# Three narrow attentions: the first iteration's stacked queries by selecting products on TensorE instead of twelve transfers, with the first steps in another order

## The chip, the cores and the metric

One Trainium2 chip, one of its cores. The metric is the time of one execution on the device in microseconds; lower is better. The whole program is one launch.

## The reference, cut to what matters

The program is four layers of a cross-attention and a feed-forward each, on x of 16 x 256 x 128 and a context of 16 x 64 x 128, all in float32. The change touches only the attentions of layers 1, 2 and 3, which have 16 heads of 8 columns. Layer 2's is:

```python
def _L2_xattn_ref(q, k, v, mask, wq, wk, wv, wo, bo):
    N, Lq, _ = q.shape
    Lk = k.shape[1]
    qh = (q @ wq).reshape(N, Lq, HEAD, HEAD_DIM)
    kh = (k @ wk).reshape(N, Lk, HEAD, HEAD_DIM)
    vh = (v @ wv).reshape(N, Lk, HEAD, HEAD_DIM)
    scores = jnp.einsum('nqha,nkha->nhqk', qh, kh)
    scores = jnp.where(mask == 0, jnp.float32(-10000000000.0), scores)
    attn = jax.nn.softmax(scores / math.sqrt(HEAD_DIM), axis=-1)
    out = jnp.einsum('nhqk,nkha->nqha', attn, vh).reshape(N, Lq, D_MODEL)
    return out @ wo + bo

x = x + _L2_xattn_ref(_layernorm(x), ctx, ctx, mask, ...)
```

Layer 1 has no projections of queries, keys and values and no mask. Layer 3 has biases on all of them and no mask.

## The kernel before, in words

`narrow_attention` (line 614) handles one such attention in one block. x lies in SBUF as 32 tiles of 128 rows. An iteration j takes 4 tiles (512 query rows, two batches); there are 8 iterations and 16 batches. The opening, that is all that stands ahead of the loop over batches in each engine's program, is written out by hand; each engine works through its own list and waits on semaphores.

**Layer norm.** VectorE makes statistics (`front_ln`, lines 158 to 174), GpSimd the reciprocal deviation (`layernorm_pool`, line 188), VectorE the normalised tile xn (`front_xn`, line 180). GpSimd then adds the output bias to x (`add_bias`, line 701).

**Queries.** TensorE transposes xn into psF (`front_x`, 824), ScalarE copies it to xT (723), TensorE multiplies by wq (`front_q`, 831; layer 1 skips the copy and the product), ScalarE writes the high part qh (733), VectorE the low part ql (1028). High and low parts are float32 rounded to the format of a single pass of TensorE, so that high*high + high*low + low*high gives nearly full precision.

**Stacks.** Of the 128 rows of qh and ql, each of 4 groups g owns 32. The stack xs of group g holds in its 96 rows high, high and low. SP's queue builds it with three transfers of 32 x 512 for each group, twelve for each iteration (`stack`, line 680). Rows 96 to 127 hold row maxima, written later.

**Keys.** TensorE multiplies the context by wk in two halves (`keys`, 819) into psY, ScalarE writes kh (716), VectorE kl (1019). For each iteration TensorE spreads kh and kl with the selecting matrix sel (`front_k`, eight small products, 841), and ScalarE writes ks in four steps (753). Rows 96 to 127 of ks are constants: the transfer of kmax lands in probs, and ScalarE copies it to the four places of ks (`maxima_off`, 780).

**Scores.** For each batch b, four steps h: TensorE makes a score product (`scores`, 850 for the mask and 856), VectorE its row maxima (`largest`, 1036). TensorE transposes the maxima (`max_T`, 872), ScalarE writes them into xs (`max_rows`, 761), TensorE makes the transposed, shifted scores (`scores_T`, 880 and 883), ScalarE the exponentials (772). Then follow the products with the values, the sums, the reciprocal and the output projection.

`keep_busy(n)` (line 910) issues n products of 128 x 512 into psV whose result nobody reads. There are 48 in each opening. The transfers of iteration 1 read high and low queries from a piece of probs (`q_parts`), so the exponentials of batch 1 wait for them as well.

Of the kernel before, what the change touches and what calls it, by code (L numbers as in the profile page):

```python
# [17 lines left out]
P = 128  # L18
# [51 lines left out]
class Program:  # L70
# [26 lines left out]
    "ones_row", "hidden_down", "w3_scales", "w3_steps", "var_half", "rstd_half", "nb_ready", "xn_act", "xn_dve", "scale_ready", "x_scaled",  # L97
# [516 lines left out]
def narrow_attention(pr, x_sb, common, dram, layer, wt, ahead):  # L614
# [8 lines left out]
    with ExitStack() as ctx:  # L623
# [24 lines left out]
        psP = ctx.enter_context(nc.psum_tensor(f"psP_a{layer}", [P, T4], F32))  # L648
        block = ctx.enter_context(nc.Block())
# [10 lines left out]
        def wait_stacked(eng, j, half):  # L660
            eng.wait_ge(stacked(j, half).sem, stacked(j, half).at(96 * (j // 2 + 1)))

        @block.sync
        def _(sp):
# [19 lines left out]
            for j in range(ITERS):  # L684
                stack(j)
                if j == 1:
                    ahead.start(pr, sp)
                if masked and j + 1 < ITERS:
                    load_mask(j + 1)

        @block.gpsimd
        def _(pool):
# [10 lines left out]

            for j in range(ITERS):
                layernorm_pool(pr, pool, j + 1, w)
                add_bias(j)
# [6 lines left out]
        def _(act):  # L713
# [11 lines left out]
            def front_q(j):  # L725
# [4 lines left out]
                if j >= 2:  # L730
                    for half in range(2):
                        wait_stacked(act, j - 1 if j > 2 else 0, half)
# [41 lines left out]
            for k in range(2):  # L774
                keys_high(k)
# [3 lines left out]
            def maxima_off(q, b):  # L779
                nc.scalar.activation(ks[MAXROW:P, q, b, :, :], probs[MAXROW:P, 0, :, 0, :], ACT.Copy)\  # L780
                    .then_inc(s("kmax_ready").sem, 1)
            front_x(0)
            front_q(0)
            front_k(0, range(4))
            front_x(1)
            act.wait_ge(s("kmax").sem, s("kmax").at(16))
            maxima_off(0, 0)
# [3 lines left out]
            for n in range(1, 4):  # L791
                maxima_off(n // 2, n % 2)
# [22 lines left out]
        def _(pe):  # L815
# [91 lines left out]
            def keep_busy(n):  # L907

                for _ in range(n):
                    nc.tensor.matmul(psV[:], sel[:, 0, :], sel[:, 0:4, :], start=True, stop=True)  # L910
            keep_busy(4)
            for k in range(2):
                keys(k)
            keep_busy(6)
            if layer == 3:
                pe.wait_ge(s("bv_ready").sem, s("bv_ready").at(1))
                nc.tensor.matmul(psP[:, 0:P], xT[:, 0:P], wo, start=True, stop=True).then_inc(s("bv_proj").sem, 1)
            front_x(0)
            keep_busy(3)
            front_q(0)  # L920
            pe.wait_ge(s("k_split").sem, s("k_split").at(2))
# [3 lines left out]
            keep_busy(4)  # L925
            pe.wait_ge(s("q_split").sem, s("q_split").at(1))
            front_x(1)
            keep_busy(3)
            front_q(1)
            pe.wait_ge(s("k_ready").sem, s("k_ready").at(4))  # L930
            front_k(1)
            keep_busy(6)
            stacks(0, 0)
            scores(0, 0)
            pe.wait_ge(s("q_split").sem, s("q_split").at(2))
            front_v(0)
            keep_busy(8)
            stacks(0, 1)
            scores(0, 1)
            scores(0, 2)  # L940
            keep_busy(2)
            scores(0, 3)
            keep_busy(6)
            max_T(0)
            keep_busy(6)
# [46 lines left out]
        def _(dve):  # L992
# [29 lines left out]
            def front_q(j):  # L1022
                dve.wait_ge(s("q_ready").sem, s("q_ready").at(j + 1))
                if j >= 2:
                    for half in range(2):
                        wait_stacked(dve, j - 1 if j > 2 else 0, half)
# [21 lines left out]
            def add(b):  # L1048
# [3 lines left out]
                nc.vector.tensor_tensor(xc, xc, psT[:, 0:ST].rearrange("p (c d) -> p c d", c=2), ALU.add).then_inc(s("x_added").sem, 1)  # L1052
            front_ln(0)
            keys_low(0)
            front_xn(0)
            keys_low(1)
            if layer == 3:
                dve.wait_ge(s("bv_proj").sem, s("bv_proj").at(1))
                nc.vector.tensor_tensor(bo[:], bo[:], psP[:, 0:P], ALU.add).then_inc(s("bv_ready").sem, 1)
            front_ln(1)  # L1060
            front_q(0)
# [1713 lines left out]
```

## Time and profile before

| what | us |
|---|---|
| median of 3 runs | 1671.5 (1663.54 to 1672.15) |
| the profiled execution's own time | 1665.9 |
| its span | 1663.8 |
| opening of layer 1, start to first transposed score product | 284.1 to 308.5 |
| opening of layer 2 | 704.7 to 728.9 |
| opening of layer 3 | 1347.4 to 1370.9 |
| busy: TensorE, VectorE, ScalarE, GpSimd | 1469.7, 1202.9, 876.4, 178.6 |

The span runs from the first to the last instruction. The busy shares are averages over eight blocks with different limits, so a stage is read from its own rows. PE is TensorE, DVE VectorE, ACT ScalarE, POOL GpSimd, SPq the queue of SyncE that issues transfers.

### The profile page before, as it was taken

The numbers are of one execution on the slowest core, as the hardware profiler recorded it, in microseconds if no ns is written. First come the engines' busy times: TensorE is split into PE (matmuls) and PEld (weight loads), VectorE is DVE, ScalarE is ACT, GpSimd is POOL, SyncE is SP. The second block draws the span as 40 slices with busy tenths as digits, with TensorE's granted clock in tenths as the row PEclk, the third lists the DMA queues.
The fourth block names the chain that finished last, engine by engine and source line by source line (L and its number), as shares of the span: only waits on it lengthen the run. The fifth ranks groups of instructions, "written<-read, shape, count | busy, mean of one in ns | idle before, by whom it ended". The sixth has DMA issues, their size and how long they took to land. (4 is left out here: it accounts for less than half of the span.)

```text
span 1663.8 us, 24219 instructions
## 1 busy us (share of the span) xinstructions
PE 1469.7 (88%) x8197; PEld 1038.3 (62%) x8197; DVE 1202.9 (72%) x2586; ACT 876.4 (53%) x1614; POOL 178.6 (11%) x172
## 2 busy tenths in 40 slices
PE   6999989788699999989979999999999988979307
PEld 5777775566466666566747867666766656645106
DVE  3888876697577767568856576867686568877896
ACT  2666644677366666466732333333333238747893
POOL 3111011112000000021510000000000011130000
PEclk9999999999799999999989999999999999989758
DMA  5000000421112211152202332543344412200001
GB/s 180 2 1 1 0 1 5 118 58 39 58 58 77 96 57 58 63 171 67 65 7 103 130 150 106 199 174 137 116 185 178 152 43 58 56 17 1 0 0 51
DMA packets 37902, 126.20 MB, mean 76 GB/s; under 512 B 10270, under 2 KB 13598, under 8 KB 26783
## 3 DMA queue, kind: packets, MB, share of 16 engines
q1 hardware_dynamic: 37790, 124.78, 21.6%
q8 instruction: 63, 1.03, 0.3%
q14 instruction: 49, 0.39, 0.1%
HBM read 103.38 MB, written 2.49 MB: 64 GB/s over the span
## 5 line engine op out<-in xcount | busy, mean ns | idle before, releaser
L1036 DVE TENSOR_REDUCE mP_a<-psY_a 128x8 f32<-128x512 f32 x192 | 125.0, 685 | 56.4 <-PE psY_a L856 55.7
L1864 ACT ACTIVATE xsh_f<-xs_f 128x512 fp32r<-128x512 f32 x128 | 79.9, 631 | 159.9 <-DVE xs_f L2109 159.2
L772 ACT ACTIVATE probs_a<-psX_a 128x512 f32<-128x512 f32 x192 | 113.3, 597 | 54.7 <-PE psX_a L883 52.8
L1621 DVE SCALAR_TENSOR_TENSOR g_f<-psU_f,cols_f1w,t_f 128x512 f32<-128x512 f32 (+1 forms) x104 | 77.9, 749 | 61.1 <-ACT t_f L1437 59.3
L1975 PE MATMUL psX_f<-xs_f,wo_f2w 128*128 128x512 f32 x256 | 119.6, 598 | 2.1 <-DVE xs_f L2109 1.5
L883 PE MATMUL psX_a<-xs_a,ks_a 128*128 128x256 f32 x384 | 95.6, 330 | 4.4 <-ACT xs_a L761 4.4
L1437 ACT ACTIVATE t_f<-psU_f,cols_f1w 128x512 f32<-128x512 f32 (+1 forms) x104 | 71.2, 685 | 52.8 <-PE psU_f L1507 52.1
L1522 PE MATMUL psO_f<-h_f,w_f1w 128*128 128x512 f32 x192 | 98.4, 595 | 0.4 <-DVE h_f L1633 0.4
L1043 DVE RECIPROCAL heads_a<-psV_a 128x256 f32<-128x256 f32 x48 | 84.1, 1752 | 17.8 <-PE psV_a L896 17.8
L856 PE MATMUL psY_a<-ks_a,xs_a 96*128 96x256 f32 x384 | 89.7, 333 | 5.0 <-issue 2.4
L2113 DVE TENSOR_TENSOR xsl_f<-xs_f,xsh_f 128x512 fp32r<-128x512 f32 x128 | 87.7, 685 | 7.7 <-ACT xsh_f L1864 6.3
L2343 PE MATMUL ps_f<-sel 128*128 128x512 f32 x76 | 24.4, 473 | 72.4 <-DVE gt_f L2570 72.4
L1507 PE MATMUL psU_f<-xh_f,w3l_f1w 128*128 128x512 f32 (+1 forms) x104 | 75.4, 725 | 6.0 <-DVE g_f L1621 5.8
L761 ACT ACTIVATE xs_a<-psT_a 32x512 fp32r<-32x512 f32 x96 | 51.5, 583 | 50.9 <-PE psT_a L872 50.9
L856 PEld LDWEIGHTS psY_a<-ks_a,xs_a 96*128 96x128 f32 x384 | 62.9, 194 | 22.6 <-issue 8.5
L883 PEld LDWEIGHTS psX_a<-xs_a,ks_a 128*128 128x128 f32 x384 | 64.8, 193 | 15.1 <-ACT xs_a L761 9.4
L1975 PEld LDWEIGHTS psX_f<-xs_f,wo_f2w 128*128 128x128 f32 x256 | 44.2, 190 | 47.1 <-issue 30.5
L188 POOL TENSOR_TENSOR rstd_f<-vareps_f,mhalf 128x4 f32<-128x4 f32 x16 | 18.0, 1128 | 510.2 <-DVE vareps_f L174 510.2
L1633 DVE TENSOR_TENSOR h_f<-act_h_f,spread_f 128x512 f32<-128x512 f32 x88 | 60.1, 683 | 10.9 <-ACT act_h_f L1446 8.3
L2343 PEld LDWEIGHTS ps_f<-sel 128*128 128x128 f32 x76 | 16.7, 232 | 76.6 <-issue 73.2
L474 PE MATMUL psC_a<-vhat_a,pT_a 128*128 128x128 f32 x512 | 63.5, 278 | 0.5 <-DVE x_sb L551 0.5
L474 PEld LDWEIGHTS psC_a<-vhat_a,pT_a 128*128 128x128 f32 x512 | 61.5, 195 | 1.3 <-issue 0.6
(437 smaller groups left out, 3932.2 us busy)
## 6 DMA issues: line engine op xcount, KB each, us to landing
spread_f<-f_routes SPq DMA_DIRECT2D x16, 1024.0 KB, 5.5
wq_f2w<-f_routes SPq DMA_DIRECT2D x16, 1024.0 KB, 4.7
wk_f2w<-f_routes SPq DMA_DIRECT2D x16, 1024.0 KB, 4.6
wv_f2w<-f_routes SPq DMA_DIRECT2D x16, 1024.0 KB, 4.6
ring_f2w<-f_routes SPq DMA_DIRECT2D x16, 1024.0 KB, 4.7
xs_a<-qh_a SPq DMA_DIRECT2D x168, 64.0 KB, 2.0
xs_a<-ql_a SPq DMA_DIRECT2D x84, 64.0 KB, 2.0
xs_a<-probs_a SPq DMA_DIRECT2D x36, 64.0 KB, 2.0
```

Source lines behind the costliest of these rows:

```text
L474: ins = nc.tensor.matmul(psC[:, 0:P], pT[:, g % 2, k * P:(k + 1) * P], vhat[:, g // TPI % 2, g % TPI // 2, k, :], start=k == 0, stop=k == ...
L772: nc.scalar.activation(probs[:, b % 2, g, :, :], psX[g % 2][:].rearrange("p (e t) -> p e t", e=2), ACT.Exp, scale=float(dv) ** -0.5).then_ ...
L856: ins = nc.tensor.matmul(psY[h % 2][:, e * GK:(e + 1) * GK], xs[0:MAXROW, j % 2, g, t:t + P], ks[0:MAXROW, j % 2, p, g, :], start=not mask ...
L883: ins = nc.tensor.matmul(psX[g % 2][:, e * ST:(e + 1) * ST], ks[:, j % 2, p, g, e * P:(e + 1) * P], xs[:, j % 2, g, p * ST:(p + 1) * ST], ...
L1036: nc.vector.tensor_reduce(mP[:, b % 2, h // 2, col:col + 8], psY[h % 2][:].rearrange("p (h k) -> p h k", h=8), axis=AX.X, op=ALU.max).then ...
L1043: nc.vector.reciprocal(heads[:, b % 2, :], psV[:, ST:2 * ST]).then_inc(s("sums_inverted").sem, 1)
L1507: ins = nc.tensor.matmul(psU[g % 2][r, half, :], wt_part[:, cs], x_part[:, q, :], start=m == 0, stop=m == 2)
L1522: nc.tensor.matmul(psO[:], w2[r, k, :], rhs, start=k == 0, stop=k == CH - 1).then_inc(s("hidden_down").sem, 1)
L1621: nc.vector.scalar_tensor_tensor(g_[r, g % 2, :], psU[g % 2][r, 0, :], cols[r, k:k + 1], t3[r, g % 2, :], ALU.add, ALU.mult).then_inc(s("h ...
L1864: nc.scalar.activation(xsh[:, e % RING, :], xs[:, e % RING, :], ACT.Copy).then_inc(s("x_high").sem, 1)
L1975: nc.tensor.matmul(psX[:], wo[:, e, :], xs[:, e % RING, :], start=e == 0, stop=e == E - 1)\
L2113: nc.vector.tensor_tensor(xsl[:, e % RING, :], xs[:, e % RING, :], xsh[:, e % RING, :], ALU.subtract)\
```

## The change

The stacks of iteration 0 come from TensorE: for each group three products with 96 columns of the selecting matrix put high, high and low at rows 0, 32 and 64 of a PSUM bank (`choose`), and VectorE (groups 0, 1) and ScalarE (groups 2, 3) copy them to xs (`keep_stack`). The banks are psX0, psX1, psT and psV, which nothing else uses by then but the fillers. `stack(0)` and its twelve transfers go. GpSimd makes the four copies of `maxima_off` in place of ScalarE. The second half of the keys, the second tile's query product and key spreading, and the first score products change places, and 20 fillers stand in place of 48.

```diff
@@ -646,6 +646,7 @@
+        stack_bank = (psX[0], psX[1], psT, psV)
@@ -658,7 +659,17 @@
         def wait_stacked(eng, j, half):
-            eng.wait_ge(stacked(j, half).sem, stacked(j, half).at(96 * (j // 2 + 1)))
+            if j == 0:
+                eng.wait_ge(s("q_stacked").sem, s("q_stacked").at(2 * half + 2))
+            else:
+                eng.wait_ge(stacked(j, half).sem, stacked(j, half).at(96 * ((j + 1) // 2)))
+
+        def wait_parts_read(eng, j):
+            if j == 2:
+                eng.wait_ge(s("q_chosen").sem, s("q_chosen").at(GROUPS))
+            else:
+                for half in range(2):
+                    wait_stacked(eng, j - 1, half)
@@ -682,7 +693,8 @@
             for j in range(ITERS):
-                stack(j)
+                if j:
+                    stack(j)
@@ -701,8 +713,17 @@
+            def maxima_off(q, b):
+                nc.gpsimd.tensor_copy(ks[MAXROW:P, q, b, :, :], probs[MAXROW:P, 0, :, 0, :]).then_inc(s("kmax_ready").sem, 1)
+
             for j in range(ITERS):
                 layernorm_pool(pr, pool, j + 1, w)
+                if not j:
+                    pool.wait_ge(s("kmax").sem, s("kmax").at(16))
+                    pool.wait_ge(s("ln_rstd").sem, s("ln_rstd").at(1))
+                    for n in range(4):
+                        maxima_off(n // 2, n % 2)
+                        pool.wait_ge(s("kmax_ready").sem, s("kmax_ready").at(n + 1))
                 add_bias(j)
...
@@ -771,25 +791,24 @@
-            for k in range(2):
-                keys_high(k)
+            keys_high(0)
...
-            def maxima_off(q, b):
-                nc.scalar.activation(ks[MAXROW:P, q, b, :, :], probs[MAXROW:P, 0, :, 0, :], ACT.Copy)\
-                    .then_inc(s("kmax_ready").sem, 1)
+            def keep_stack(g):
+                act.wait_ge(s("q_chosen").sem, s("q_chosen").at(g + 1))
+                act.wait_ge(s("q_stacked").sem, s("q_stacked").at(g))
+                nc.scalar.activation(xs[0:MAXROW, 0, g, :], stack_bank[g][0:MAXROW, :], ACT.Copy).then_inc(s("q_stacked").sem, 1)
             front_x(0)
             front_q(0)
             front_k(0, range(4))
+            for g in (2, 3):
+                keep_stack(g)
+            keys_high(1)
             front_x(1)
-            act.wait_ge(s("kmax").sem, s("kmax").at(16))
-            maxima_off(0, 0)
             front_q(1)
             act.wait_ge(s("v_zeroed").sem, s("v_zeroed").at(1))
             front_v(0)
-            for n in range(1, 4):
-                maxima_off(n // 2, n % 2)
             max_rows(0)
@@ -908,41 +927,48 @@
+            sel_row = sel[:].rearrange("p k c -> p (k c)")
+
+            def choose(g):
+                bank, (high, low) = stack_bank[g], q_parts(0)
+                for r, part in enumerate((high, high, low)):
+                    first = (4 + g) * P + GF * (1 - r)
+                    ins = nc.tensor.matmul(bank[0:MAXROW, :], sel_row[:, first:first + MAXROW], part, start=r == 0, stop=r == 2)
+                ins.then_inc(s("q_chosen").sem, 1)
             keep_busy(4)
-            for k in range(2):
-                keys(k)
-            keep_busy(6)
+            keys(0)
...
+            keep_busy(3)
             front_x(0)
             keep_busy(3)
             front_q(0)
-            pe.wait_ge(s("k_split").sem, s("k_split").at(2))
+            keys(1)
+            pe.wait_ge(s("k_split").sem, s("k_split").at(1))
...
             front_k(0)
-            keep_busy(4)
+            pe.wait_ge(s("q_ready").sem, s("q_ready").at(1))
             pe.wait_ge(s("q_split").sem, s("q_split").at(1))
+            for g in range(GROUPS):
+                choose(g)
             front_x(1)
-            keep_busy(3)
-            front_q(1)
-            pe.wait_ge(s("k_ready").sem, s("k_ready").at(4))
-            front_k(1)
-            keep_busy(6)
             stacks(0, 0)
             scores(0, 0)
+            front_q(1)
+            front_k(1)
+            pe.wait_ge(s("k_split").sem, s("k_split").at(2))
+            stacks(0, 1)
+            scores(0, 1)
+            keep_busy(3)
+            scores(0, 2)
             pe.wait_ge(s("q_split").sem, s("q_split").at(2))
             front_v(0)
-            keep_busy(8)
-            stacks(0, 1)
-            scores(0, 1)
-            scores(0, 2)
-            keep_busy(2)
             scores(0, 3)
-            keep_busy(6)
+            keep_busy(3)
             max_T(0)
-            keep_busy(6)
+            keep_busy(4)
             pe.wait_ge(s("kmax_ready").sem, s("kmax_ready").at(4))
@@ -1050,27 +1075,32 @@
+            def keep_stack(g):
+                dve.wait_ge(s("q_chosen").sem, s("q_chosen").at(g + 1))
+                nc.vector.tensor_copy(xs[0:MAXROW, 0, g, :], stack_bank[g][0:MAXROW, :]).then_inc(s("q_stacked").sem, 1)
             front_ln(0)
+            front_xn(0)
             keys_low(0)
-            front_xn(0)
-            keys_low(1)
...
+            front_q(0)
             front_ln(1)
-            front_q(0)
-            front_xn(1)
             if masked:
                 front_mask(0)
+            for g in range(2):
+                keep_stack(g)
+            front_xn(1)
             dve.wait_ge(s("mP_zeroed").sem, s("mP_zeroed").at(1))
+            largest(0, 0)
+            keys_low(1)
+            largest(0, 1)
             front_q(1)
-            for h in range(2):
-                largest(0, h)
             front_ln(2)
```

TensorE in layer 2's opening. Before, from the end of the second tile's key spreading (psF holds queries or values, psY the scores, a2 marks layer 2's attention):

```order
L910 MATMUL psV_a2<-sel 128x512 x6
L850 MATMUL psY0_a2<-maskb_a2,identb 128x512
L856 MATMUL psY0_a2<-ks_a2,xs_a2 128x256 x2
L835 MATMUL psF_a2<-ws_a2w,ctxT 128x128 x2
L910 MATMUL psV_a2<-sel 128x512 x8
L850 MATMUL psY1_a2<-maskb_a2,identb 128x512
L856 MATMUL psY1_a2<-ks_a2,xs_a2 128x256 x2
```

Now, from the selecting products (L936) to the first score product (L869, L875) and the second tile's query product:

```order
L936 MATMUL psX0_a2<-qh_a2,sel 96x512 x2
L936 MATMUL psX0_a2<-ql_a2,sel 96x512
L936 MATMUL psX1_a2<-qh_a2,sel 96x512 x2
L936 MATMUL psX1_a2<-ql_a2,sel 96x512
L936 MATMUL psT_a2<-qh_a2,sel 96x512 x2
L936 MATMUL psT_a2<-ql_a2,sel 96x512
L936 MATMUL psV_a2<-qh_a2,sel 96x512 x2
L936 MATMUL psV_a2<-ql_a2,sel 96x512
L843 MATMUL psF_a2<-ident,xn_a2 128x128 x4
L869 MATMUL psY0_a2<-maskb_a2,identb 128x512
L875 MATMUL psY0_a2<-ks_a2,xs_a2 128x256 x2
L850 MATMUL psF_a2<-xT_a2,ws_a2w 128x512
```

The first score product now stands ahead of the second tile's query product and key spreading, directly behind the second tile's transposes.

VectorE in the same place. Before, from the end of the first statistics:

```order
L174 SCALAR_TENSOR_TENSOR vareps_a2<-mv_a2 128x4
L1019 SCALAR_TENSOR_TENSOR kl_a2<-psY0_a2,cols_a2w,kh_a2 128x512
L180 TENSOR_SCALAR xn_a2<-x_sb,mean_a2,rstd_a2 128x128 x4
L1019 SCALAR_TENSOR_TENSOR kl_a2<-psY1_a2,cols_a2w,kh_a2 128x512
L158 BN_STATS stats_a2<-x_sb 128x6 x4
```

Now:

```order
L174 SCALAR_TENSOR_TENSOR vareps_a2<-mv_a2 128x4
L180 TENSOR_SCALAR xn_a2<-x_sb,mean_a2,rstd_a2 128x128 x4
L1045 SCALAR_TENSOR_TENSOR kl_a2<-psY0_a2,cols_a2w,kh_a2 128x512
L1053 SCALAR_TENSOR_TENSOR ql_a2<-psF_a2,cols_a2w,qh_a2 128x512
L158 BN_STATS stats_a2<-x_sb 128x6 x4
```

The normalised tile comes ahead of the low keys, and the low queries ahead of the second statistics. GpSimd now, where before L701 (here L713) followed the first L188 directly:

```order
L188 TENSOR_TENSOR rstd_a2<-vareps_a2,mhalf 128x4
L717 CAST ks_a2<-probs_a2 32x1024 x4
L713 TENSOR_TENSOR x_sb<-x_sb,bo_a2w 128x512
L188 TENSOR_TENSOR rstd_a2<-vareps_a2,mhalf 128x4
L713 TENSOR_TENSOR x_sb<-x_sb,bo_a2w 128x512
```

The four copies stand ahead of the bias addition and of the second tile's reciprocal deviation.

## Rows read from the trace of the kernel before

**Rows 1.** Windows, the openings of layers 1 and 2: stretch, length, busy time and instructions per engine, TensorE's granted clock, DMA

```profile
284.00:308.50 24.50, 20.11 (x90) 14.36 (x91) 13.15 (x50) 11.77 (x22) 7.59 (x8) 0.93 0.26 64
...
704.70:728.90 24.20, 21.20 (x100) 14.49 (x100) 13.48 (x51) 13.11 (x25) 7.78 (x8) 1.00 0.31 82
```

**Rows 2.** Timeline, opening of layer 2: start, duration, engine, line [idle before <- releaser]

```profile
706.55 1.01 POOL L188 TENSOR_TENSOR rstd_a<-vareps_a,mhalf 128x4 f32<-128x4 f32 x1 [0.39 <-DVE vareps_a L174]
...
708.23 1.12 DVE L180 TENSOR_SCALAR xn_a<-x_sb,mean_a,rstd_a 128x128 f32<-128x128 f32 x4
...
711.91 0.69 ACT L733 ACTIVATE qh_a<-psF_a,cols_a2w 128x512 fp32r<-128x512 f32 x1 [1.22 <-PE psF_a L831]
...
712.63 0.75 DVE L1028 SCALAR_TENSOR_TENSOR ql_a<-psF_a,cols_a2w,qh_a 128x512 fp32r<-128x512 f32 x1 [1.04 <-ACT qh_a L733]
...
715.22 0.60 ACT L723 ACTIVATE xT_a<-psF_a 128x512 f32<-128x512 f32 x1
...
717.68 1.60 PE L910 MATMUL psV_a<-sel 128*128 128x512 f32 x6
...
719.79 0.69 DVE L1036 TENSOR_REDUCE mP_a<-psY_a 128x8 f32<-128x512 f32 x1 [1.21 <-PE psY_a L856]
...
722.99 0.39 PE L850 MATMUL psY_a<-maskb_a,identb 128*128 128x512 bf16 x1 [0.94 <-DMA xs_a<-ql_a]
...
723.66 0.69 DVE L1036 TENSOR_REDUCE mP_a<-psY_a 128x8 f32<-128x512 f32 x1 [3.18 <-PE psY_a L856]
...
727.20 0.44 PE L872 MATMUL psT_a<-ident,mP_a 128*128 128x128 f32 x2 [0.78 <-DVE mP_a L1036]
...
728.76 1.28 ACT L772 ACT_TABLE_LOAD   x1
```

**Rows 3.** Timeline, opening of layer 1

```profile
285.92 1.01 POOL L188 TENSOR_TENSOR rstd_a<-vareps_a,mhalf 128x4 f32<-128x4 f32 x1 [0.38 <-DVE vareps_a L174]
...
303.34 0.69 DVE L1036 TENSOR_REDUCE mP_a<-psY_a 128x8 f32<-128x512 f32 x1 [3.81 <-PE psY_a L856]
...
306.88 0.44 PE L872 MATMUL psT_a<-ident,mP_a 128*128 128x128 f32 x2 [0.91 <-DVE mP_a L1036]
...
308.54 0.40 PE L883 MATMUL psX_a<-xs_a,ks_a 128*128 128x256 f32 x2
```

**Rows 4.** Timeline, opening of layer 3

```profile
1349.16 1.01 POOL L188 TENSOR_TENSOR rstd_a<-vareps_a,mhalf 128x4 f32<-128x4 f32 x1 [0.39 <-DVE vareps_a L174]
...
1352.96 1.27 POOL L701 TENSOR_TENSOR x_sb<-x_sb,bo_a3w 128x512 f32<-128x512 f32 x1 [2.79 <-DVE bo_a3w L1059]
...
1353.63 0.62 DVE L169 TENSOR_TENSOR mv_a<-stats_a 128x4 f32<-128x4 f32 x1
...
1363.73 7.51 SPq L680 DMA_DIRECT2D xs_a<-probs_a  x12
...
1365.67 0.69 DVE L1036 TENSOR_REDUCE mP_a<-psY_a 128x8 f32<-128x512 f32 x1 [2.72 <-PE psY_a L856]
...
1369.21 0.44 PE L872 MATMUL psT_a<-ident,mP_a 128*128 128x128 f32 x2 [0.91 <-DVE mP_a L1036]
```

**Rows 5.** Groups by form, whole span: count | busy us, mean ns

```profile
L138 POOL CAST wqh_f2w<-wq_f2w 128x2048 fp32r<-128x2048 f32 x1 | 1.9, 1893 | 0.0
...
L2128 DVE TENSOR_SCALAR p_f<-p_f,rs_f 128x256 f32<-128x256 f32 x16 | 5.7, 354 | 0.6
...
L2128 DVE TENSOR_SCALAR p_f<-p_f,rs_f 128x128 f32<-128x128 f32 x16 | 4.6, 286 | 0.6
```

**Rows 6.** The mask's line (min/median/max ns, first and last start), and timeline rows elsewhere

```profile
L1008 DVE TENSOR_SCALAR maskb_a<-maskf_a x8: 415/418/3403, 714.3 to 829.4; 128x512 bf16<-128x512 int32 x8
...
827.91 4.63 POOL L140 TENSOR_TENSOR wvl_f2w<-wv_f2w,wvh_f2w 128x2048 fp32r<-128x2048 f32 x1
...
245.22 6.50 POOL L1191 TENSOR_TENSOR rstd_f<-arg_f,mhalf_f 128x8 f32<-128x8 f32 x4 [1.09 <-DVE arg_f L1264]
...
246.91 8.29 DVE L1268 TENSOR_SCALAR xn_f<-x_sb,mean_f,rstd_f 128x128 f32<-128x128 f32 x32 [1.84 <-POOL rstd_f L1191]
```

More of the change, by code:

```diff
@@ L96 @@
     "k_proj", "k_high", "kmax", "kmax_ready", "stacked0", "stacked1", "stacked2", "stacked3", "mP_zeroed", "v_zeroed", "v_proj", "k_spread", "k_ready", "max_T", "max_ready",
-    "ones_row", "hidden_down", "w3_scales", "w3_steps", "var_half", "rstd_half", "nb_ready", "xn_act", "xn_dve", "scale_ready", "x_scaled",
+    "ones_row", "hidden_down", "q_chosen", "q_stacked", "w3_scales", "w3_steps", "var_half", "rstd_half", "nb_ready", "xn_act", "xn_dve", "scale_ready", "x_scaled",
     "gate_int", "gated", "gs_scaled", "o_made", "o_scaled", "o_int", "spread0", "spread1", "spread2", "spread3", "scores_T", "bv_ready", "bv_proj",
@@ L730, in front_q @@
                 if j >= 2:
-                    for half in range(2):
-                        wait_stacked(act, j - 1 if j > 2 else 0, half)
+                    wait_parts_read(act, j)
                 nc.scalar.activation(q_parts(j)[0], psF[:], ACT.Identity, bias=cols[:, 0:1]).then_inc(s("q_ready").sem, 1)
@@ L1024, in front_q @@
                 if j >= 2:
-                    for half in range(2):
-                        wait_stacked(dve, j - 1 if j > 2 else 0, half)
+                    wait_parts_read(dve, j)
                 high, low = q_parts(j)
@@ L1106, in narrow_attention @@
     n1 = ITERS
-    counts = dict(**ahead.counts, k_proj=2, k_high=2, k_split=2, kmax=16, kmax_ready=4, stacked0=48 * n1, stacked1=48 * n1, stacked2=48 * n1, stacked3=48 * n1, mP_zeroed=1, v_zeroed=1, ln_var=n1, ln_rstd=n1, ln_out=n1,
+    counts = dict(**ahead.counts, k_proj=2, k_high=2, k_split=2, kmax=16, kmax_ready=4, q_chosen=GROUPS, q_stacked=GROUPS, stacked0=48 * n1 - 96, stacked1=48 * n1 - 96, stacked2=48 * n1, stacked3=48 * n1, mP_zeroed=1, v_zeroed=1, ln_var=n1, ln_rstd=n1, ln_out=n1,
                   bias_added=n1, ln_T=n1, xT_ready=n1, q_proj=n1, q_ready=n1, q_split=n1, v_proj=n1, v_ready=n1, k_spread=n1,
```

## The prediction

> **What bounds the kernel now.** I read the page first. TensorE is busy for 88% of the span and VectorE for 72%, so neither is bound everywhere, and the chain of waits reaches back over only the last part of the span; it names no line of the attentions' first steps. What the change is worth is therefore read from the three openings, that is from the start of each narrow attention to its first transposed score product. The windows view gives 24.5 and 24.2 us for layers 1 and 2 [rows 1]; layer 3's is of the same kind. TensorE is busy for 20.1 and 21.2 us of them, but 48 of its products there are fillers that nobody reads (4+6+3+4+3+6+8+2+6+6), so it isn't the bound either. The timeline shows the chain. I take layer 2 [rows 2]: the reciprocal deviation ends at 706.55 + 1.01 = 707.56, the first normalisation starts only at 708.23 (a 0.75 us step on the keys stands ahead of it), the low part of the queries starts at 712.63, and then the twelve transfers run. The first row maximum starts at 719.79, the second not before 723.66, because its score product at 722.99 ended an idle time that a transfer had caused (DMA xs_a<-ql_a). After it VectorE runs without a gap: a maximum, the statistics of tile 2, two maxima, and the transposition of the maxima at 727.20. So the late event is the second maximum. The layer-1 opening has it at 303.34, with the transposition at 306.88 and the first transposed product at 308.54 [rows 3]; layer 3 has 1365.67 and 1369.21 [rows 4].
>
> **The change, part by part.** My zero is the end of the reciprocal deviation, R: 286.93, 707.56 and 1350.17 [rows 2, 3, 4].
>
> *Twelve transfers of stacked queries go.* They free SP's queue. In their place TensorE gets twelve products of 512 columns. Six fillers of that size take 1.60 us [rows 2], some 0.25 each, so 12 cost about 3 us; 28 fillers (48 to 20) go at about 7 us. The four results are copied out of PSUM, two by VectorE, two by ScalarE: each about the 0.69 us of a row maximum, which also reads 512 columns there, 0.64 from start to start.
>
> *Layer 2.* The normalisation starts at R, 0.67 earlier, and with it all that follows: the low queries run from 711.96 to 712.7. VectorE then makes the statistics of tile 1. Their price follows from 727.20 - 723.66 = 3.54, less three maxima at 0.64: some 1.6 us, to 714.3. The mask takes 0.42 [rows 6], to 714.75, and two copies to 716.05. The stacks of groups 0 and 1 left TensorE by about 714.3, so VectorE is the later. Normalisation of tile 1 (1.12) ends at 717.15, transposes and score products take 1.1 (my estimate, from the 0.44 of two transposes in the row at 727.20), and the first maximum starts at 718.25 instead of 719.79. From ScalarE's copy of the transposed tile to the end of the key spreading were 717.68 - 715.22 = 2.46 us [rows 2]; with the copy at 718.05, behind ScalarE's own two stack copies and its second key step, this gives 720.5, and the second maximum at 721.15 instead of 723.66. Then a maximum 0.64, low queries 0.7, statistics 1.6, two maxima 1.28: the transposition comes at 725.35 instead of 727.20. **Gain 1.85 us.** The last block of fillers shrinks from 6 to 4, but here that gives nothing: ScalarE loads a table for 1.28 us after the maxima rows [rows 2], and this is the later.
>
> *Layer 3.* A bias product and three fillers hold TensorE until about 1351.75, so only 0.3 of the 0.67 us comes through. Low queries end at 1355.75, statistics at 1357.3, copies 1358.6, normalisation 1359.75, first maximum 1360.8, second 1363.7 instead of 1365.67, transposition 1367.95 instead of 1369.21, gain 1.26. There is no table load; the maxima rows are ready 1.1 us after the transposition starts, and four fillers end then, where six took 1.66 (308.54 - 306.88 in layer 1 [rows 3]). That is 0.45 more. **Gain 1.7 us.**
>
> *Layer 1* has no query projection, so its queries wait for the transfers longest and gain most. Low queries end at 290.6. The statistics would end at 292.15, but their first step reads two SBUF tensors just as GpSimd starts the bias addition (about 291.4, for 1.27 us [rows 4]). In layer 3 the same step, of four elements, took 0.62 us when it met this addition, up to the addition's end [rows 4]; so I let it wait until 292.7 and the statistics end at 293.4. Copies 294.7, normalisation 295.8, first maximum 296.8, key step, second maximum 298.7 instead of 303.34, transposition 302.95 instead of 306.88, and the fillers' 0.45: **gain 4.4 us** (5.4 if the two don't meet).
>
> *GpSimd takes the four copies of the maxima rows from ScalarE.* Its cast of 2048 elements per partition took 1.9 us [rows 5], so 1024 take about 1.0, four with their waits 4.3 us, from R on. Behind them in its queue stand the bias addition (1.3) and the next reciprocal deviation (1.0), which VectorE wants at R + 7.8 in layer 1 and at R + 8.4 in the others; ready at R + 6.6, it isn't late. The price per copy has two bounds: 1.0 by the cast row, 2.5 by the addition's rate (1.27 for 512). I take 1.0, the same kind of operation. ScalarE is freed of 4.2 us that lay beside waits: nothing.
>
> *Transfers of iteration 1* now start when its low queries are ready, not behind the others. In layer 3 they began at 1363.73 and took 7.51 to issue [rows 4]; now about 1365.1, so they land near 1374.6. The products that need the second half stand some 0.8 us behind that. I cost it at nothing; that cover is thin.
>
> Sum: 1.85 + 1.7 + 4.4 = 7.95 us. The loop behind the openings is unchanged and its queues shift as a whole. The profiled execution took 1665.9 us (span 1663.8), so **1657.9**. The three runs shown have a median of 1671.5, from 1663.5 to 1672.2; the profile stands in their lower half, and by the median the same sum gives 1663.6. A measurement of this kernel can tell about 0.5%, 8.3 us, from no change.
>
> **Where the trace speaks against it.** GpSimd's first copy and the first normalisation both start at R. A VectorE operation that converts the mask takes 0.42 us as a rule and took 3.40 at 829.43, up to 832.83, beside a GpSimd operation that ended at 832.54 [rows 6]. The normalisation seems to be of the same doubled kind: a tensor-scalar step grows from 286 to 354 ns between 128 and 256 elements [rows 5], 0.53 ns per element, where a row maximum needs 0.69 us for 512. Against this, 32 normalisations ran at 8.29 us, 0.26 each, from 246.91 on, while GpSimd's four steps of 6.50 us lay beside the first 4.8 us of them [rows 6]. But those GpSimd steps read 8 elements, a copy reads 1024. The Trainium skill (SBUF — State Buffer, Who interferes with whom) says that VectorE and GpSimd share one pair of ports as an exclusive lock, that whoever starts first holds it for its whole instruction, and that tensor-scalar steps in a two-port mode need it. The mask's row agrees; the 32 normalisations don't show it.
>
> **Rivals.** *The port, turn by turn:* each of the four normalisation steps but the first waits for one copy of 1.0 us, so tile 0 is ready 3.1 us later in each opening. Layer 2 then loses 1.25 and layer 3 1.0; layer 1, where the addition no longer meets the statistics, keeps 2.8. Net gain 0.5: **1665.4**. For it speaks the mask's row, against it the 32 steps. *The port, once:* only one copy gets in between, 1.05 us late: gain 5.4, **1660.5**. By the page's rule alone one of these two holds, and which depends on who asks first after each step. *The change does nothing:* the openings' gain is used up by a wait in the first two batches, above all for the transfers of iteration 1: **1665.9**. *Slower, by TensorE's clock:* layer 1's opening was granted 0.93 in the mean, layer 2's 1.00 [rows 1]. With 28 fillers fewer and 12 products more TensorE is busy for about 17 of 22.3 us in layer 2 instead of 21.2 of 24.2. If it fell to the lower level of 1.2 GHz from the first wait on, transposes, projections, spreading and scores on the chain (about 5.6 us in layers 2 and 3, 4 in layer 1) would take twice as long: +15.2 - 7.95 = 7.3 us slower, **1673.2**; it decides against the change when over half of this work is at the lower level. Layer 2's opening, though, kept the full clock through idle gaps of 0.94 and 0.78 us [rows 1, 2]. *Slower, by GpSimd:* at 2.5 us per copy the next reciprocal deviation ends at R + 12.5, 4.1 us late in layers 2 and 3 and 4.7 in layer 1, net 4.9 us slower, **1670.8**; it costs from 1.4 us per copy on and turns the sign from 2.1 on. The cast row speaks against it.
>
> **Chances and range.** Forecast 0.50, port once 0.15, port turn by turn 0.20, nothing 0.06, clock 0.06, slow copies 0.03. The range reaches from 1653 (layer 1 without its meeting, 1 us less, and the spread of runs) to 1671 (turn by turn, or the forecast by the median of the runs, with that spread). The forecast's sum lies just below the 0.5% mark, and half of its own width is above it: faster by over 0.5% 0.29 (half of the forecast's chance and a little of the rest), within 0.5% 0.64 (the other half and the port rivals), slower by over 0.5% 0.07 (the clock, where it stays low into the first batches, and the slow copies).
>
> **What would show it.** Right: first transposed product about 20 us after the start in layer 1 and about 22 in layers 2 and 3; no wait of a score product for a transfer in the openings; the second maximum 2 to 5 us earlier; GpSimd's copies near 1.0 us. Port rival: the four first normalisation steps take 2 to 4 us together, not 1.12. Clock rival: a granted clock under 0.9 in an opening. Wrong altogether: score products of batch 2 released by a transfer, or openings shorter with the time given back in the first two batches.

## The result, and the profile after

The changed kernel takes 1675.1 us in the median (1667.9 to 1681.4) where the kernel before took 1669.5 (1663.5 to 1677.5) beside it: **ratio 1.0037, 95% interval 1.0025 to 1.0049**, some 6 us slower. The forecast was 1657.9, 8 us faster, and the range ended at 1671. The profiled execution is the slowest of its runs, 1681.4 us with a span of 1679.4, so its rows show where time goes, and only the runs say how much.

The openings, from GpSimd's first fill to the first transposed product, last 22.7, 25.9 and 25.7 us instead of 24.4, 24.1 and 23.5. The windows view of the changed kernel shows them, then 7 us of layer 2's opening and 8 us of its loop (columns as in [rows 1]):

```profile
283.50:306.20 22.70, 17.79 (x74) 12.28 (x75) 16.84 (x52) 8.24 (x20) 11.36 (x12) 0.85 0.08 20
707.90:733.70 25.80, 20.13 (x82) 13.28 (x82) 17.18 (x53) 9.45 (x22) 11.45 (x12) 0.87 0.14 38
1359.80:1385.50 25.70, 19.85 (x81) 13.00 (x82) 17.04 (x53) 9.80 (x23) 11.38 (x12) 0.87 0.07 19
714.00:721.00 7.00, 6.70 (x20) 4.31 (x21) 2.70 (x10) 1.28 (x2) 2.48 (x3) 0.55 0.00 0
757.00:765.00 8.00, 6.33 (x21) 4.50 (x22) 6.10 (x17) 2.84 (x5) 1.01 (x1) 0.57 0.16 46
```

TensorE's granted clock is 0.85 to 0.87 in the means, where layer 2's opening had 1.00 [rows 1], and near 0.5, the level of 1.2 GHz, in the 7 us behind 714. The timeline of that opening shows what came ahead of it:

```profile
709.67 1.01 POOL L188 TENSOR_TENSOR rstd_a<-vareps_a,mhalf 128x4 f32<-128x4 f32 x1 [0.39 <-DVE vareps_a L174]
...
710.71 3.54 DVE L180 TENSOR_SCALAR xn_a<-x_sb,mean_a,rstd_a 128x128 f32<-128x128 f32 x4 [1.12 <-POOL rstd_a L188]
710.81 4.45 POOL L717 CAST ks_a<-probs_a 32x1024 fp32r<-32x1024 f32 x4
...
714.30 1.11 PE L843 MATMUL psF_a<-ident,xn_a 128*128 128x128 f32 x4 [3.68 <-DVE xn_a L180]
...
716.49 1.91 PE L850 MATMUL psF_a<-xT_a,ws_a2w 128*128 128x512 f32 x2
...
718.19 1.91 PE L838 MATMUL psY_a<-ctxT,ws_a2w 128*128 128x512 f32 x2
...
725.56 0.69 DVE L1061 TENSOR_REDUCE mP_a<-psY_a 128x8 f32<-128x512 f32 x1 [1.27 <-PE psY_a L875]
...
728.33 0.69 DVE L1061 TENSOR_REDUCE mP_a<-psY_a 128x8 f32<-128x512 f32 x1 [1.41 <-PE psY_a L875]
...
732.52 0.44 PE L891 MATMUL psT_a<-ident,mP_a 128*128 128x128 f32 x2 [0.93 <-DVE mP_a L1061]
...
733.77 0.59 PE L902 MATMUL psX_a<-xs_a,ks_a 128*128 128x256 f32 x2
```

The four normalising steps of tile 0 start 0.1 us ahead of GpSimd's four casts (the copies of the maxima; the trace names them CAST) and last 3.54 us instead of 1.12 [rows 2]. The view of that line, cut to this opening, gives the shortest, the median and the longest of the four in ns:

```profile
L180 DVE TENSOR_SCALAR xn_a<-x_sb,mean_a,rstd_a x4: 345/1126/1193, 710.7 to 713.1; 128x128 f32<-128x128 f32 x4
```

One step got in ahead of the first cast, at 0.35 us; each of the others took about as long as one cast (1.04 to 1.14 us). TensorE meanwhile stands idle for 3.68 us, and from the transposes on it is at the low clock: the query projection takes 1.91 us where at full clock, at 725.85, it takes 1.12. Counted from R, here 709.67 + 1.01 = 710.68, the first row maximum comes 14.9 us later, where it was 12.2 before, and the second 17.65, where it was 16.1 [rows 2]: the transfers' wait is gone, and more than it was worth has been lost ahead of it.

The loop lost time too, above all in one place. The timeline of VectorE and SP's queue in layer 2 of the changed kernel:

```profile
740.95 0.43 SPq L105 DMA_DIRECT2D wq_f2w<-in_F_wq  x1
...
743.07 0.82 SPq L680 DMA_DIRECT2D maskf_a<-in_mask  x1
...
743.93 0.64 SPq L681 DMA_DIRECT2D maskf_a<-in_maskT  x1
...
746.90 1.75 DVE L1068 RECIPROCAL heads_a<-psV_a 128x256 f32<-128x256 f32 x1
...
756.99 0.43 DVE L1034 TENSOR_SCALAR maskb_a<-maskf_a 128x512 bf16<-128x512 int32 x1 [5.33 <-DMA maskf_a<-in_maskT]
...
758.53 1.75 DVE L1068 RECIPROCAL heads_a<-psV_a 128x256 f32<-128x256 f32 x1
```

The third mask stands behind 4 MB of weights in the queue. VectorE waits 5.33 us for it, the clock falls (0.57 in the mean of the 8 us from 757 on), and two batches take 11.6 and 10.9 us instead of 8.2 to 8.4. The kernel before waited there too, but less, and its batches took 8.2 to 8.4 us all the same:

```profile
748.02 0.43 DVE L1008 TENSOR_SCALAR maskb_a<-maskf_a 128x512 bf16<-128x512 int32 x1 [1.18 <-DMA maskf_a<-in_maskT]
```

### The profile page after: what moved, and what is told of

Read it like the earlier page. It is cut to its first block and busy times, and to the rows that moved or that the text cites. A ratio compares the mean times of both kernels' runs of the same rounds, so it can differ in the third digit from the quotient of the medians.

```text
span 1679.4 us, 24111 instructions
## 1 busy us (share of the span) xinstructions
PE 1475.6 (88%) x8149; PEld 1040.5 (62%) x8149; DVE 1214.5 (72%) x2592; ACT 866.5 (52%) x1608; POOL 191.6 (11%) x184
## 3 DMA queue, kind: packets, MB, share of 16 engines
q8 instruction: 62, 1.02, 0.2%
## 5 line engine op out<-in xcount | busy, mean ns | idle before, releaser
L875 PE MATMUL psY_a<-ks_a,xs_a 96*128 96x256 f32 x384 | 92.5, 340 | 3.3 <-issue 2.0
L875 PEld LDWEIGHTS psY_a<-ks_a,xs_a 96*128 96x128 f32 x384 | 65.2, 200 | 19.7 <-issue 10.2
L188 POOL TENSOR_TENSOR rstd_f<-vareps_f,mhalf 128x4 f32<-128x4 f32 x16 | 18.0, 1128 | 510.3 <-DVE vareps_f L174 510.3
L1663 DVE TENSOR_TENSOR h_f<-act_h_f,spread_f 128x512 f32<-128x512 f32 x88 | 60.2, 684 | 10.9 <-ACT act_h_f L1476 8.3
L773 ACT ACTIVATE ks_a<-psP_a,rowmask 96x512 fp32r<-96x512 f32 x96 | 59.8, 682 | 7.2 <-PE psP_a L860 7.2
```

The lines of the kernel that those rows point to most:

```text
L875: ins = nc.tensor.matmul(psY[h % 2][:, e * GK:(e + 1) * GK], xs[0:MAXROW, j % 2, g, t:t + P], ks[0:MAXROW, j % 2, p, g, :], start=not mask ...
```

## The experiments

Three theories stood at the start. A: the casts hold up tile 0's normalisation, TensorE idles, its clock falls. B: the loss is the wait for the mask in layer 2. C: the new order itself costs. Each run was timed beside the kernel before on the same chip. The table gives the ratio, the difference that it makes on 1668 us, the three openings and the wait for a mask in layer 2, the last two from the profiles.

| run | ratio (95%) | us | openings, us | mask |
|---|---|---|---|---|
| kernel before | 1 | 0 | 24.4, 24.1, 23.5 | 1.18 |
| changed kernel | 1.0037 (1.0025 to 1.0049) | +6.2 | 22.7, 25.9, 25.7 | 5.33 |
| e1 maxima on ScalarE | 0.9951 (0.9936 to 0.9966) | -8.2 | 19.2, 21.5, 21.1 | 3.89 |
| e2 casts behind tile 0 | 0.9992 (0.9978 to 1.0006) | -1.3 | 21.4, 22.4, 21.8 | 5.29 |
| e3 more fillers | 1.0004 (0.9990 to 1.0018) | +0.7 | 21.0, 23.9, 23.0 | 3.22 |
| e4 weights later | 1.0043 (1.0025 to 1.0061) | +7.2 | 22.7, 26.5, 26.1 | 5.67 |
| e5 casts, old order | 1.0053 (1.0033 to 1.0073) | +8.8 | 26.3, 27.4, 27.1 | 1.31 |
| e6 as e1, mask first | 0.9957 (0.9941 to 0.9973) | -7.2 | 19.0, 21.5, 21.1 | none |
| e7 changed, mask first | 1.0017 (1.0000 to 1.0034) | +2.8 | 22.7, 25.8, 25.6 | none |
| e8 before, mask first | 0.9998 (0.9986 to 1.0010) | -0.3 | 25.4, 24.1, 23.5 | none |
| e9 as e1, weights first | 0.9958 (0.9947 to 0.9970) | -7.0 | 19.1, 22.0, 21.0 | none |
| e10 casts behind tile 1 | 0.9980 (0.9965 to 0.9995) | -3.3 | 19.3, 21.7, 21.1 | 5.70 |
| e11 as e10, weights first | 0.9944 (0.9929 to 0.9960) | -9.3 | 19.3, 21.5, 21.1 | none |

An opening is read from one profile each. e8 changes nothing in layer 1, and its opening there took 25.4 us instead of 24.4, so a difference of 1 us in a single one can be chance.

**e1: the casts' work on ScalarE.** The lines that go are GpSimd's, behind tile 0's deviation; those that come are ScalarE's.

```diff
-                    for n in range(4):
-                        maxima_off(n // 2, n % 2)
...
+            maxima_off(0, 0)
             front_x(0)
...
             front_q(1)
+            for n in range(1, 4):
+                maxima_off(n // 2, n % 2)
```

> The changed kernel with the four copies of the maxima on ScalarE again (one ahead of tile 0's transposed copy, three behind tile 1's query step), nothing else undone. Theory A (the GpSimd casts make tile 0's four normalising steps last 3.54 us instead of 1.11; TensorE then idles 2.1 to 3.7 us and its clock falls to 1.2 GHz for some 8 us): the steps take 1.1 us again, the idle stretch ahead of the first transposes shrinks by 2.4 us, the openings of attentions 1 to 3 are each 3 to 5 us shorter than in the changed kernel, and the whole is 1662 to 1667 us, under the kernel before. Theory B (the loss lies in attention 2's loop, where the second mask comes late behind 4 MB of weights): the steps are as short as A says, but the loop's stall of 5 us stays, and the total falls by 3 to 7 us at most, to 1668 to 1672. Theory C (the new order itself is what costs, with fewer fillers): no change over 2 us, 1673 to 1677.

1660.3 us: below even A's 1662 to 1667, and far from what B and C expected; the openings are 3.5, 4.4 and 4.7 us shorter than in the changed kernel, within A's 3 to 5. The timeline of layer 2's opening in e1:

```profile
704.72 1.05 ACT L795 ACTIVATE ks_a<-probs_a 32x1024 fp32r<-32x1024 f32 x1
704.76 1.11 DVE L180 TENSOR_SCALAR xn_a<-x_sb,mean_a,rstd_a 128x128 f32<-128x128 f32 x4 [1.12 <-POOL rstd_a L188]
...
705.93 0.66 PE L842 MATMUL psF_a<-ident,xn_a 128*128 128x128 f32 x4 [1.26 <-DVE xn_a L180]
...
715.32 0.69 DVE L1060 TENSOR_REDUCE mP_a<-psY_a 128x8 f32<-128x512 f32 x1 [1.27 <-PE psY_a L874]
...
717.39 2.94 ACT L795 ACTIVATE ks_a<-probs_a 32x1024 fp32r<-32x1024 f32 x3
...
717.99 0.69 DVE L1060 TENSOR_REDUCE mP_a<-psY_a 128x8 f32<-128x512 f32 x1 [1.32 <-PE psY_a L874]
...
722.18 0.44 PE L890 MATMUL psT_a<-ident,mP_a 128*128 128x128 f32 x2 [0.92 <-DVE mP_a L1060]
```

The steps take 1.11 us, TensorE's idle time ahead of the transposes is 1.26 instead of 3.68, and the windows view of e1 shows the clock at 1.00 in the openings of layers 2 and 3, without one filler more:

```profile
284.30:303.60 19.30, 17.47 (x75) 12.87 (x75) 14.37 (x52) 12.39 (x24) 7.16 (x8) 0.82 0.09 24
701.90:723.40 21.50, 17.64 (x83) 11.71 (x84) 14.58 (x53) 13.59 (x26) 7.26 (x8) 1.00 0.17 45
1343.50:1364.60 21.10, 17.11 (x81) 11.48 (x81) 14.46 (x53) 13.88 (x27) 7.13 (x8) 1.00 0.08 23
```

Theory C falls: in layers 2 and 3 the new order with its 28 fillers fewer keeps the clock where nothing holds up tile 0. (Layer 1's 0.82 has a fall at the opening's start, as before the change, and one near 299.)

**e2: the same casts on GpSimd, behind tile 0's output.**

```diff
-                    pool.wait_ge(s("ln_rstd").sem, s("ln_rstd").at(1))
+                    pool.wait_ge(s("ln_out").sem, s("ln_out").at(1))
```

> The changed kernel with GpSimd's four casts waiting for tile 0's normalised output instead of its reciprocal deviation: same engine, same work, another place. Theory A: the same gain as with the copies on ScalarE (1662 to 1667), since nothing waits for the casts before the first transposed product, some 20 us later; but steps of VectorE on tile 0's keys and queries that run beside them could be slower by up to 2 us per opening if those forms share the port too. Theory B: 1668 to 1672, with the stall at the second mask as before. Theory C: 1673 to 1677.

1668.4: about half of the gain that A expected, above A's range and in B's, though tile 0's steps are short again (1.11 us), as A says. The expectation didn't name why. The timeline of e2, layer 1, has part of the answer:

```profile
288.66 4.34 POOL L717 CAST ks_a<-probs_a 32x1024 fp32r<-32x1024 f32 x4 [1.30 <-DVE xn_a L180]
...
290.15 0.75 DVE L1053 SCALAR_TENSOR_TENSOR ql_a<-psF_a,cols_a1w,qh_a 128x512 fp32r<-128x512 f32 x1 [0.58 <-ACT qh_a L753]
...
290.82 0.86 DVE L158 BATCH_NORM_STATS2 stats_a<-x_sb 128x6 f32<-128x128 f32 x4
...
292.10 0.93 DVE L172 TENSOR_SCALAR mean_a<-mv_a 128x4 f32<-128x4 f32 x1
...
293.09 1.30 POOL L713 TENSOR_TENSOR x_sb<-x_sb,bo_a1w 128x512 f32<-128x512 f32 x1
293.12 1.28 DVE L174 SCALAR_TENSOR_TENSOR vareps_a<-mv_a 128x4 f32<-128x4 f32 x1
```

Tile 0 is free, but the short steps of tile 1's statistics meet what the casts have pushed there. One on 128x4 elements, 0.17 us elsewhere, takes 0.93 up to the end of the last cast (293.0), and L174 takes 1.28 beside the bias addition of 1.30, which used to be over by then. In layers 2 and 3 the first such step (L169) took 1.02 and 0.89 beside that addition. This is most of the openings' difference to e1, 2.1, 0.9 and 0.8 us. They make 3.7 of the 6.9 us between the two runs; most of the rest is the mask, behind which two batches of layer 2 took 11.6 and 10.8 us in e2's profile and 10.2 and 8.3 in e1's. Beside the same casts the low queries (0.75) and the four statistics steps (0.86) took what they take alone. The deviation of tile 1 was not queued behind the casts, as the expectation of e10 below has it: GpSimd waited 0.71 us for VectorE ahead of it in layer 2.

**e3: fillers against the clock, casts left.**

```diff
-            keep_busy(3)
+            keep_busy(16 if masked else 11)
             front_x(0)
```

> The changed kernel with 16 fillers (attention 2) or 11 (1 and 3) instead of 3 ahead of the first transposes, so that TensorE isn't idle while it waits for tile 0; the casts stay where they are. If the fallen clock is half of the opening's loss (Theory A), the granted clock stays at 1.00 up to the first softmax, and each opening gains 1 to 3 us: 1667 to 1672. If the clock costs nothing because VectorE and ScalarE set the pace there, the clock rises and the time stays at 1674 to 1677. If the fillers come to lie in the path, it is 1677 or more.

1667.6, within A's numbers. The windows view of e3, the same stretches:

```profile
282.50:303.50 21.00, 18.05 (x82) 12.83 (x83) 16.83 (x52) 8.24 (x20) 11.35 (x12) 0.92 0.09 22
704.30:728.20 23.90, 20.57 (x95) 14.14 (x95) 16.99 (x53) 9.56 (x22) 11.48 (x12) 1.00 0.15 41
1349.10:1372.10 23.00, 19.00 (x89) 13.00 (x89) 16.04 (x53) 9.89 (x23) 11.40 (x12) 1.00 0.08 21
```

The steps still take 3.54 us in layers 1 and 2, and the clock is 1.00 in layers 2 and 3. The openings shrink by 1.7, 2.0 and 2.7 us: 6.4 for the clock. From there to e1 they shrink by 1.8, 2.4 and 1.9: 6.1 for the casts beside the steps. In layer 3 of this profile the casts began 0.4 us behind the first step instead of 0.1, and the steps took 2.69 us, so up to 0.85 of its 2.7 us are not the clock's, and the split is 5.5 to 7.0 at the other end. The two are of one size, and the first is caused by the second: in e1, with the casts away, the clock of layers 2 and 3 is back without a filler.

**e4: the weights one iteration later.**

```diff
-                if j == 1:
+                if j == (2 if masked else 1):
                     ahead.start(pr, sp)
```

> The changed kernel with the next block's 4 MB of weights in attention 2 asked for one iteration later, behind the third iteration's stacking transfers (attentions 1 and 3 as they are). Theory B (VectorE waits 5.33 us for the third mask, which stands behind those weights in the queue, and TensorE's clock falls after it): the wait goes, two batches that took 11.6 and 10.9 us take 8.3 again, and the total falls by 5 to 8 us, to 1667 to 1670. Theory A alone (openings): the wait was an accident of one profile, and the total stays within 1.5 us of the changed kernel's, 1674 to 1677. If the third stacking or the fourth mask then comes late instead, a wait of the same kind stands an iteration later and the gain is under 2 us.

No gain. The row of e4 for the fourth mask shows the third of the outcomes:

```profile
770.64 0.43 DVE L1034 TENSOR_SCALAR maskb_a<-maskf_a 128x512 bf16<-128x512 int32 x1 [5.67 <-DMA maskf_a<-in_maskT]
```

Whatever mask stands behind the weights is late; batches of 12.0 and 10.5 us stand there now. So e4 didn't test B, and e7 did.

**e5: the casts alone, in the kernel before.** Its GpSimd part is the change's, and ScalarE's four copies go.

```diff
+                if not j:
...
+                    pool.wait_ge(s("ln_rstd").sem, s("ln_rstd").at(1))
+                    for n in range(4):
+                        maxima_off(n // 2, n % 2)
...
                 add_bias(j)
```

> The kernel before, in its own order and with its transfers, but with the four copies of the maxima as GpSimd casts at the place where the change puts them (behind tile 0's reciprocal deviation); ScalarE's four copies of 1 us are gone. Theory A (the casts share a port with VectorE's normalising steps, whatever the rest of the order): tile 0's four steps take 3.5 us instead of 1.1, each of three openings is 2 to 3 us longer plus what a fallen clock adds, and the time is 5 to 15 us above the kernel before. If the casts hurt only in the new order, because there the transposes wait for nothing else, the old order hides them and the time is within 2 us of the kernel before; if ScalarE's copies were in the path, it is 1 to 3 us faster.

1676.4, 8.8 us slower than before by the ratio, and its openings are longer by 1.8, 3.3 and 3.6 us, 8.6 together: the casts cost this with no product selected and no step reordered. The rows of e5, layer 3:

```profile
1357.56 4.34 POOL L705 CAST ks_a<-probs_a 32x1024 fp32r<-32x1024 f32 x4
...
1358.10 3.88 DVE L180 TENSOR_SCALAR xn_a<-x_sb,mean_a,rstd_a 128x128 f32<-128x128 f32 x4
```

VectorE's steps (3.88 us here) end with the casts' train: they last as long as casts remain. In layer 1, where tile 0 began 2.0 us behind the first cast, its four steps took 2.68 us.

**e6 to e8: the mask ahead of the weights.** The same edit in e1, in the changed kernel and in the kernel before:

```diff
+                if masked and j + 1 < ITERS:
+                    load_mask(j + 1)
                 if j == 1:
                     ahead.start(pr, sp)
-                if masked and j + 1 < ITERS:
-                    load_mask(j + 1)
```

> The changed kernel with the maxima's copies on ScalarE (which measured 1660.3 us) and, in attention 2, the third mask asked for ahead of the next block's 4 MB of weights instead of behind them. Theory B' (a faster opening runs into the mask behind the weights: 3.89 us of wait there, and a batch of 10.2 instead of 8.4 us): the wait goes and 1.5 to 2.5 us with it, 1658 to 1659, the fastest yet. If the weights now delay the third iteration's stacking transfers instead, or the wait had slack behind it, it stays at 1660 to 1661 or gets worse.

> The changed kernel, casts on GpSimd as they are, with the third mask ahead of the weights. In its profile the mask was waited for 5.33 us, and two batches took 11.6 and 10.9 us instead of 8.3, the clock at 1.2 GHz for 7 us. Theory B: those 5 to 6 us come back, 1669 to 1671. If that stall was put right later in the loop anyway, or moves to the stacking transfers as it moved to the fourth mask when the weights went an iteration later, under 2 us: 1673 to 1676. The openings stay as slow as in the changed kernel under both.

> The kernel before with the third mask ahead of the weights, nothing else: the control for the two runs above. Its own wait there is 1.18 us, so at most 1.2 us can be gained: 1667 to 1668.5 if the wait is in the path, no change if it has slack. A gain above 2 us would mean that the mask's place costs the kernel more than its wait shows.

In the changed kernel (e7) it gives back 3.3 us, 1.0037 to 1.0017, a little less than the 4 to 6 expected. The two intervals overlap, so the size is loose: the profiles of the two differ by 5.9 us in the two batches behind the mask. All its batches in the first half of the loop take 8.2 to 8.4 us. In the kernel before (e8) it gives nothing: its wait of 1.18 us had slack. In e1 (e6) the wait goes, but the batch after it takes 9.9 us, since the weights now lie ahead of a stacking transfer, and the total stays. So B holds as a second loss, smaller than that in the openings, which exists only where the order has moved.

**e9 to e11: casts behind tile 1, weights at once.** e9 is e1 with the weights ahead of the loop; e10 is the changed kernel with the casts behind tile 1's output; e11 has both edits, on the changed kernel:

```diff
+            ahead.start(pr, sp)
             for j in range(ITERS):
...
-                if j == 1:
-                    ahead.start(pr, sp)
...
-                if not j:
+                if j == 1:
                     pool.wait_ge(s("kmax").sem, s("kmax").at(16))
-                    pool.wait_ge(s("ln_rstd").sem, s("ln_rstd").at(1))
+                    pool.wait_ge(s("ln_out").sem, s("ln_out").at(2))
```

> The changed kernel with the maxima's copies on ScalarE (1660.3 us) and, in each narrow attention, the next block's weights asked for at once, behind the first mask, instead of behind the second iteration's stacking transfers. The queue and the DMA engines are idle there for some 10 us, since the change took the first iteration's transfers away. Theory B': in attention 2 neither the mask (3.89 us of wait) nor a stacking transfer (the 9.9 us batch that took the mask's place when the mask went first) has the 4 MB ahead of it any more, every batch takes 8.2 to 8.4 us: 1657.5 to 1659. If the weights delay the second mask or the second iteration's transfers in the opening instead, the opening grows by 2 us or more and the time is 1661 to 1664.

> The changed kernel with GpSimd's four casts behind tile 1's normalised output, so that neither tile 0's nor tile 1's normalisation has a cast beside it. With the casts behind tile 0's output the time was 1668.4 us, and its profile shows VectorE's 128x4 steps of tile 1's statistics beside casts at 0.93 and 1.28 us instead of 0.16, and tile 1's reciprocal deviation queued behind the casts. Theory A' (what costs is what stands beside and behind the casts on VectorE and GpSimd, not the engine that they are on): both are gone, the openings are as short as with the copies on ScalarE (19.2, 21.5 and 21.1 us), and the time is 1659 to 1663. Rival (casts on GpSimd cost wherever they stand): 1666 to 1669.

> The two edits above together: casts on GpSimd behind tile 1's output, and the weights at once. If each does what its theory says and they don't meet: 1656.5 to 1659, the fastest. If the casts beside tile 2's statistics cost in the opening, 1 to 3 us more than the version with ScalarE's copies.

e10's openings are those of e1 to 0.2 us. The rows of e10, layer 2, show what stands beside the casts now:

```profile
713.41 4.35 POOL L717 CAST ks_a<-probs_a 32x1024 fp32r<-32x1024 f32 x4 [1.49 <-DVE xn_a L180]
...
714.54 0.69 DVE L1061 TENSOR_REDUCE mP_a<-psY_a 128x8 f32<-128x512 f32 x1 [1.27 <-PE psY_a L875]
715.15 0.74 DVE L1045 SCALAR_TENSOR_TENSOR kl_a<-psY_a,cols_a2w,kh_a 128x512 fp32r<-128x512 f32 x1
```

A row maximum and the low keys, both reading PSUM, take their usual 0.69 and 0.74 us: the same casts on the same engine cost nothing there. (The bias addition behind them still held one step on 128x4 elements in layer 1, for 0.71 us.) Its time, 1663.8, is just above what was expected; it has the longest wait for the mask (5.70 us, a batch of 12.0). e11 takes that wait away and gains 6 us more by the ratio: 1658.6 us, 0.9944, faster than both kernels (from e1 its interval doesn't part it). e9 was to be as fast, and wasn't (1660.7): layer 2, from GpSimd's first fill to ScalarE's first step of the feed-forward, takes 157.8 us, 1.6 less than in e1, but layer 1 with its feed-forward takes 2.0 us more, with one batch of 8.5 us in its profile; against e1 and e11 the intervals overlap.

## Why the prediction was wrong

**The step that failed** is the cost of GpSimd's four copies. Their own length was right (4.45 us for four; 4.3 forecast), and so was their effect on tile 1's deviation, ahead of which GpSimd waited 4.96 us for VectorE in layer 2. But what they do to VectorE was put at nothing: the normalisation beside them was costed at its old 1.12 us, and it took 3.54. The "port, turn by turn" rival had this mechanism, at 3.1 us per opening (it was 2.4) and with a chance of 0.20. The row that should have weighed most, the mask conversion that took 3.40 us beside a GpSimd operation [rows 6], was set against 32 normalisations that ran at 0.26 us beside steps on 8 elements. The copies were of the first kind: three of the four steps took as long as a cast in the changed kernel's profile, and all four in layers 2 and 3 of e4 (1.18 to 1.22 us each). The Trainium skill (SBUF — State Buffer, Who interferes with whom) states that whoever issues first has the shared pair of ports for the whole instruction and that the other blocks until then. The trace agrees: 0.93 and 1.28 us for steps of 0.17, up to the end of the cast or addition beside them.

**The rivals were taken as exclusive, and one caused the other.** The clock had a chance of 0.06, by the idle gaps of the kernel before (up to 0.94 us) and the lost fillers. The prediction didn't ask what the port's delay does to TensorE: in the changed kernel it makes an idle time of 2.1 to 3.7 us ahead of the transposes, and the clock is at 0.5 by the end of it or within 1 us behind it. (In the first two openings of e5 an idle time of 1.8 us there left it at 1.00.) The rivals stood at 1665.4 for the port alone and 1673.2 for the clock alone; what happened is both, and the mask. The clock's size was over-estimated (15.2 us if whole, 5.5 to 6.4 measured in the openings).

**A wait outside the openings.** "The loop is unchanged and its queues shift as a whole" did not hold. SP's weights follow the second iteration's low queries, which the new order computes last: the first large one (wq) was issued 33.1 us after layer 2's start instead of 28.1, while the consumer of the mask behind them moved by 1.7. That costs 3.3 us by e7, 5.9 by the profiles. The prediction looked at the stacking transfers for such a thing and not at the mask. The transfers of iteration 1, whose cover it called thin, released no score product. One of a later iteration did in layer 1 (0.53 us at 344.28, and a batch of 9.2 us instead of 7.1 behind it, the clock at 0.50); e1 has 0.29 us there and a batch of 7.6. Whether the change or chance sets that size is not shown.

**What held.** With the casts out of the way (e1) the openings are 19.2, 21.5 and 21.1 us, where 20, 22 and 22 were forecast, and the whole gains 8.2 us by the ratio where the sum gave 7.95. That the two agree so well is luck: the openings gained 10.3 us, and the loop gave about 2 back at the mask. Layer 1's opening gained 5.2 (4.4 forecast, 5.4 without the meeting of the addition, and in e1 they don't meet: that step takes 0.17 us at most), layer 2's 2.6 (1.85), layer 3's 2.5 (1.7). The selecting products, their copies and the new order together do what the sum said, and somewhat more. That these twelve transfers are gone was not tried by itself.

The sum of the parts against the measurement: openings -1.7, +1.8 and +2.2 make +2.3, the mask +3.3, together 5.6 of the measured 6.2 us. The first part is from single profiles, and the second is the loose size from e7, so that they meet this closely proves little.

## What to carry to other kernels

Price a helper engine's work by what runs beside it, not by its own length: four casts of 1.1 us on an idle engine cost 12.5 us in three openings, and nothing there when moved 8 to 10 us later. When a delay makes TensorE idle for some microseconds, add what the lower clock costs behind it, and don't hold the two as alternatives. When a step is moved, look at everything that its queue issues behind it, and at what each of those transfers feeds.

## What the runs showed of the hardware

- A VectorE step can wait for a whole GpSimd instruction, whatever its own size: 0.93 us for 128x4 elements beside a cast, 1.28 beside an addition of 1.30. Four normalising steps beside four casts took 3.54 us, in the changed kernel's profile in all three openings, and up to 4.53 in e4's, against 1.11 alone: the steps and the casts take turns.
- Not every step is held: in e2 four statistics steps reading SBUF (0.86 us) and a step with a PSUM operand (0.75) ran beside the casts in their usual time, and in e10 so did a row maximum from PSUM (0.69). A tensor-tensor step on 128x4 elements was held by the bias addition (1.02); beside the casts none shows which kind it is, since in e2's layer 1 the three that fell there ended with one cast or ran across the 0.06 us between two. What decides was not tried.
- The casts were hardly slowed: 4.34 to 4.46 us for four, with VectorE's held steps beside them or without.
- 16 or 11 fillers in place of 3 before a late product kept the clock at 1.00 through two openings and gave back 5.5 us of 1675 by the ratio, without taking away the delay that had made the idle time.
